# Moving four w2 lower halves to GpSimd, batch 6's routing into the FFN, and three small products to side banks

## What was changed

- The choice, rank and places of the batch before the last (batch 6) leave the last quad and the time right behind it for tiles 0 and 1 of the FFN; its `send` goes to tile 2, and the padding of the experts' lists, which waits for the places, behind the load of tile 4's rows.
- `add_b_out` of the last batch, which waits for the `send` two batches back, goes from the last quad (`gq == 3`) to the first one (`gq == 0`) of that batch.
- GpSimd subtracts w2 chunks 4, 7, 10 and 13 of 16; VectorE keeps 12. ScalarE makes w2's upper halves behind the last `out_high`.
- In the last batch ScalarE does three copies out of PSUM that VectorE did (`v1a`, `v1b`, `tf`), and VectorE's w1 chunks are put at other places of its order.
- TensorE does part of the last output product before the transposes of the last quad, part before its `attend`; the transposes of the first two tiles' rows go before that `attend` too.
- Three small products (`rk0`, `tf`, `lg`) leave the ring of two PSUM banks for the score banks 2 and 3, with semaphores of their own (`side_done`, `side_free`).

```diff
-        rk6_ps = banks[2]
+        rk6_ps = banks[4]
+        xt_first_ps = banks[2:4]
...
+        STEP_OF = {"rk0": 0, "tf": 2, "lg": 3}
+        SIDE = [(b, name) for b in range(B) for name in ("rk0", "tf", "lg") if b >= (2 if name == "rk0" else 1)]
+
+        def side(b, name):
+
+            return s_ps[2 if name == "rk0" else 3], side_done, side_free, SIDE.index((b, name))
+
+        def ring(b, name):
+            jb = job(b, name)
+            return bank_of(jb), m_done, m_free, jb
+
+        def sides_before_scores(n):
+
+            b, gq = divmod(n - 1, 4)
+            return sum((c, STEP_OF[name]) <= (b, gq) for c, name in SIDE)
+
+        def xt_bank(n):
+
+            return xt_first_ps[n] if n < 2 else xt_ps[n % 2]
...
+        W2_POOL = (4, 7, 10, 13)
...
-            sp.wait_ge(run_done, 1)
-            for e in range(E):
-                row = sp.value_load(run_i[0:1, e:e + 1], min_val=0, max_val=ROWS - PAD)
-                pad(bass.ds(row, PAD), PAD)
-
             for n in range(NG - 2):
                 sp.wait_ge(xfg_done, n + 1)
                 sp.wait_ge(idx_done, n + 1)
                 load_rows(n + 2, n % 2)
+                if n == 2:
+                    sp.wait_ge(run_done, 1)
+                    for e in range(E):
+                        row = sp.value_load(run_i[0:1, e:e + 1], min_val=0, max_val=ROWS - PAD)
+                        pad(bass.ds(row, PAD), PAD)
...
-                if gq == 3 and last:
+                if gq == 0 and last:
                     add_b_out(b)
...
+                if n == 2:
+                    send(B - 2)
...
-            send(B - 2)
             pool.wait_ge(b2_in, 16)
             pool.wait_ge(pv_done, NQ)
             tile_x(0, 0, 0)
+            for c in W2_POOL:
+                pool.wait_ge(f2_hi_done, c + 1)
+                lo = ffn_chunk(w2_lo, c)
+                g.tensor_tensor(lo, lo.bitcast(F32), ffn_chunk(w2_hi, c).bitcast(F32),
+                                ALU.subtract).then_inc(f2_lo_done, 1)
             expert_tiles(step, pool)
...
+            def v_evacuate_act(jb, hf, kt):
+                act.wait_ge(m_free, jb)
+                act.wait_ge(m_done, jb + 1)
+                c = (hf * TB + kt) * CH
+                a.activation(v_sb[:, c:c + CH], bank_of(jb), ACT.Copy).then_inc(m_free, 1)
+
+            def xf_evacuate_act(site, split):
+                bank, done, freed, c = site
+                act.wait_ge(xt_done, split)
+                act.wait_ge(freed, c)
+                act.wait_ge(done, c + 1)
+                a.activation(xt_f[:, :], bank[:, :], ACT.Copy).then_inc(freed, 1)
...
+                if last and gq == 2:
+                    v_evacuate_act(job(b, "v1a"), 1, 0)
...
+                if last and gq == 2:
+                    v_evacuate_act(job(b, "v1b"), 1, 1)
+                    xf_evacuate_act(side(b, "tf"), B)
...
             quads(body)
-            w2_high(0, 4)
-            out_high(NQ - 1)
...
             xg_evacuate(0, 0)
             xg_evacuate(1, 1)
-            w2_high(4, 12)
+            out_high(NQ - 1)
+            w2_high(0, 12)
...
-            W1_EARLY = {0: (), 1: (), 2: (6, 7), 3: (10,)}
+            W1_EARLY = {0: (), 1: (), 2: (6,), 3: ()}
...
+                    if c in W2_POOL:
+                        continue
...
+                if gq == 2 and last:
+                    w1_low(7)
...
                 if gq == 3 and last:
-                    w1_low(11)
+                    w1_low(10, 11)
...
                         logits(side(b, "lg"))
-                        choose(job(b, "lg"))
+                        if not last:
+                            choose(side(b, "lg"))
...
             w1_low(12)
-            dve.wait_ge(rk6_done, 1)
-            link(v.tensor_copy(rkc[:, :], rk6_ps[:, 0:2 * TB * E]))
-            places(B - 2)
-            v.tensor_copy(run_i[:, :], run[:, :]).then_inc(run_done, 1)
+            xg_low(0, 0)
+            xg_low(1, 1)
             w1_low(13)
             out_low(NQ - 1)
-            xg_low(0, 0)
-            xg_low(1, 1)
             w1_low(14, 15)
...
                     w2_low(10, FCH)
+                    choose(side(B - 1, "lg"))
                 if n == 1:
+                    dve.wait_ge(rk6_done, 1)
+                    v.tensor_copy(rkc[:, :], rk6_ps[:, 0:2 * TB * E]).then_inc(rk6_free, 1)
+                    dve.wait_ge(rk6_free, 1)
+                    places(B - 2)
+                    v.tensor_copy(run_i[:, :], run[:, :]).then_inc(run_done, 1)
...
                 pe.wait_ge(m_free, qk_job(n, k) + 1)
+                if k == 1 and n > 0:
+                    wait(pe, side_free, sides_before_scores(n))
...
+            def project_out_part(t, a, z):
+
+                pe.wait_ge(m_free, job(B, f"out{t}") - 1)
+                return project_out_pairs(job(B, f"out{t}"), t, 1, a, z)
...
+                if not more:
+                    project_out_part(0, 0, HP - 4)
+                    project_out_part(1, 0, HP - 4)
                 transpose_p(n, 0)
                 transpose_p(n, 1)
...
                 else:
-                    pe.wait_ge(m_free, job(B, "out0"))
-                    project_out_pairs(job(B, "out0"), 0, 1, 0, HP - 4)
-                    rank(B - 2, rk6_ps).then_inc(rk6_done, 1)
+                    pe.wait_ge(ol_done, n)
+                    project_out_part(0, HP - 4, HP - 2)
+                    project_out_part(1, HP - 4, HP - 2)
+                    x_in_tile(0, 0)
+                    pe.wait_ge(side_free, side(b, "lg")[3] + 1)
+                    x_in_tile(1, 1)
...
-            x_in_tile(0, 0)
-            x_in_tile(1, 1)
-            project_out_pairs(job(B, "out0"), 0, 1, HP - 4, HP - 2)
-            project_out_pairs(job(B, "out1"), 1, 1, 0, HP - 2)
             pe.wait_ge(ol_done, NQ)
...
+                if n == 1:
+                    pe.wait_ge(ysb_done, 1)
+                    rank(B - 2, rk6_ps).then_inc(rk6_done, 1)
+                if n == 2:
+                    pe.wait_ge(rk6_free, 1)
```

More of the change, by code:

```diff
@@ L200, in attention_and_routed_ffn @@
         m_done, m_free = sem("m_done"), sem("m_free")
-        rk6_done = sem("rk6_done")
+        side_done, side_free = sem("side_done"), sem("side_free")
+        rk6_done, rk6_free = sem("rk6_done"), sem("rk6_free")
         var_done, rstd_done, xn_done = sem("var_done"), sem("rstd_done"), sem("xn_done")
@@ L243, in attention_and_routed_ffn @@
         FIRST = ("qa0", "qb0", "pc", "qa1", "qb1", "px", "qa2", "v1a", "qb2", "v1b", "qa3", "v0a", "qb3", "v0b")
[L244 to L248, removed]
+        SECOND = ("qa0", "out0", "qb0", "pc", "qa1", "out1", "qb1", "px", "qa2", "v1a", "qb2", "v1b",
+                  "qa3", "v0a", "qb3", "v0b")
+        JOBS = ("qa0", "out0", "qb0", "pc", "qa1", "out1", "qb1", "px", "qa2", "v1a", "qb2", "v1b",
+                "qa3", "v0a", "qb3", "v0b")
+        LAST = ("qa0", "out0", "qb0", "qa1", "out1", "qb1", "qa2", "v1a", "qb2", "v1b")
         AFTER = ("out0", "out1", "tf", "lg", "rk")
@@ L260, in bank_of @@
         def bank_of(jb):
-            last = {job(B, "out0"): banks[1][:, :], job(B, "out1"): banks[3][:, :],
-                    job(B, "tf"): banks[5][:, :], job(B, "lg"): banks[5][:, :], job(B, "rk"): banks[4][:, :]}
+            last = {job(B, "tf"): banks[5][:, :], job(B, "lg"): banks[5][:, :], job(B, "rk"): banks[4][:, :]}
             return last[jb] if jb in last else m_ps[jb % 2][:, :]
+        STEP_OF = {"rk0": 0, "tf": 2, "lg": 3}
[10 more added lines that the diff above has]
+            return xt_first_ps[n] if n < 2 else xt_ps[n % 2]
         def weight_slot(c):
@@ L745, in _ @@
             quads(body)
-            w2_high(0, 4)
-            out_high(NQ - 1)
             def xg_evacuate(n, par):
                 act.wait_ge(xgt_ps_done, n + 1)
-                a.activation(xgt_hi[:, par * DC * P:(par + 1) * DC * P], xt_ps[par][:, 0:DC * P],
+                a.activation(xgt_hi[:, par * DC * P:(par + 1) * DC * P], xt_bank(n)[:, 0:DC * P],
                              ACT.Copy).then_inc(xgt_hi_done, 1)
@@ L896, in _, with xf_evacuate, logits, choose @@
             by_expert = lambda tl: tl[:, :].rearrange("p (t e) -> p t e", e=E)
-            def xf_evacuate(jb, split):
+            def xf_evacuate(site, split):
+                bank, done, freed, c = site
                 dve.wait_ge(xt_done, split)
[L900 to L910, removed]
+                dve.wait_ge(done, c + 1)
+                v.tensor_copy(xt_f[:, :], bank[:, :]).then_inc(freed, 1)
+            def logits(site):
+                bank, done, freed, c = site
+                dve.wait_ge(done, c + 1)
+                v.tensor_tensor(by_expert(lgb), bank[:, 0:TB * E].rearrange("p (t e) -> p t e", e=E),
+                                br_c[:, :].unsqueeze(1).broadcast_to((P, TB, E)), ALU.add).then_inc(freed, 1)
+            def choose(site):
+                dve.wait_ge(site[2], site[3] + 1)
```

(83 more changed lines are left out.)

## The computation

```python
x = x + xattn(layernorm(x), ctx)           # 8 batches of 256 tokens, width 256, 16 heads of 64
x = x + routed_ffn(layernorm(x))           # 4 experts, each 256 -> 1024 -> 256

# xattn
q = (layernorm(x) * gamma + beta) @ w_q ; k, v = split(ctx @ w_kv)
attn = softmax(q * SCALE @ k.T) ; out = (attn @ v) @ w_out + b_out ; return out * tanh(gate)
# routed_ffn
top = argmax(x @ Wr + br)                  # one expert for each token
h1 = relu(x @ We1[top] + be1[top]) ; return h1 @ We2[top] + be2[top]
```

## Where the time went without the edit

| what | value |
|---|---|
| time, median of 3 | 560.52 us (559.85 to 561.74) |
| profiled execution: its own time, its span | 560.77 us, 558.8 us |
| busy: TensorE, VectorE, ScalarE, GpSimd | 521.3, 369.3, 304.1, 220.2 us |
| TensorE busy in 60 to 352 us | 59.85 of 60, 79.73 of 80, 79.83 of 80, 71.70 of 72 us |
| TensorE busy in 352 to 400 us (last batch) | 41.39 of 48 us |
| TensorE busy in 400 to 415 and 415 to 430 us (entry of the FFN) | 14.18 and 7.23 of 15 us |
| mean granted clock of TensorE, 415 to 430 us | 0.77 |
| the chain that ended last | TensorE 83%, VectorE 9%, ScalarE 3% |

### Profiler output for the unedited kernel

How to read it: one execution, slowest core, us unless ns; L and a number is a source line. 1 busy time by engine, 2 the same in 40 slices (tenths; PEclk the granted TensorE clock), 3 DMA queues, 4 the chain that set the end, 5 groups by cost and what they waited for, 6 DMA issues and landing times.

```text
span 558.8 us, 11714 instructions
## 1 busy us (share of the span) xinstructions
PE 521.3 (93%) x4202; PEld 454.7 (81%) x4202; DVE 369.3 (66%) x887; ACT 304.1 (54%) x865; POOL 220.2 (39%) x266
## 2 busy tenths in 40 slices
PE   3899999999999999999999999988785989999995
PEld 2778898889889889889888988876665989999994
DVE  3887657666765875675687477689785675555552
ACT  4777766676756667755676665676750111112220
POOL 1254443254453355435344534555421332223331
PEclk9999999999999999999999999999797999999998
DMA  7600062000000000000000000313750111111100
GB/s 269 229 22 1 2 233 88 1 21 1 2 20 20 2 20 21 1 1 21 20 2 20 1 2 12 115 66 114 272 154 0 39 59 39 40 40 39 32 26 11
DMA packets 20614, 29.00 MB, mean 52 GB/s; under 512 B 2383, under 2 KB 17104, under 8 KB 20432
## 3 DMA queue, kind: packets, MB, share of 16 engines
q1 hardware_dynamic: 17792, 19.86, 11.4%
q0 software_dynamic: 1680, 4.22, 2.0%
q10 hardware_dynamic: 1088, 4.19, 2.0%
HBM read 22.06 MB, written 6.60 MB: 51 GB/s over the span
## 4 chain that ended last, share of the span: by engine, by line
PE 83%; DVE 9%; ACT 3%; issue 1%; DMA 1%; POOL 1%; DVEq 0%; POOLq 0%; SPq 0%
PE bank L1234 18%; PE bank L1235 16%; PE bank L1236 16%; PE bank L1300 9%; PE bank L1287 9%; PE bank L1273 8%; PE bank L1444 3%; PE bank L1261 2%; ACT p_sb L647 2%; DVE w_lo L1039 2%; PE bank L1323 1%; DMA w_lo<-in_w_kv 1%; DVE w_lo L1031 1%; DVE t_f L927 1%; POOL p_sb L541 1%
## 5 line engine op out<-in xcount | busy, mean ns | idle before, releaser
L541 POOL TENSOR_TENSOR p_sb<-p_sb,inv_sum 128x512 f32<-128x512 f32 x128 | 132.4, 1048 | 160.9 <-DVE inv_sum L869 160.9
L647 ACT ACTIVATE p_sb<-bank,neg_max 128x256 f32<-128x256 f32 x256 | 118.8, 478 | 36.7 <-DVE neg_max L863 36.7
L655 ACT ACTIVATE pt_sb<-bank 128x512 f32<-128x512 f32 x128 | 70.4, 605 | 61.6 <-PE bank L1287 61.6
L863 DVE TENSOR_REDUCE neg_max<-bank 128x2 f32<-128x512 f32 x128 | 81.3, 679 | 10.0 <-PE bank L1273 9.9
L762 ACT ACTIVATE h1t_hi<-bank 128x512 fp32r<-128x512 f32 x38 | 20.7, 595 | 112.4 <-PE bank L1444 112.4
L858 DVE TENSOR_TENSOR qk_lo_sb<-bank,qk_hi_sb 128x512 fp32r<-128x512 f32 x64 | 44.1, 688 | 54.1 <-ACT qk_hi_sb L642 54.1
L1287 PE MATMUL bank<-ident,p_sb 128*128 128x128 f32 x512 | 69.4, 279 | 7.9 <-DVE o_lo L876 5.3
L1287 PEld LDWEIGHTS bank<-ident,p_sb 128*128 128x128 f32 x512 | 59.7, 145 | 12.3 <-POOL p_sb L541 10.1
L1300 PE MATMUL bank<-pt_sb,v_sb 128*64 128x256 f32 x512 | 62.3, 385 | 0.0
L600 POOL DMA_INDIRECT out_x<-y_sb,idx x19 | 19.1, 1004 | 94.0 <-DVE y_sb L1150 94.0
L647 ACT ACTIVATION_READ_ACCUMULATOR p_sb<-bank,neg_max 128x1 f32 x256 | 54.0, 211 | 0.0
(11 more groups left out here) (173 smaller groups left out, 1373.4 us busy)
## 6 DMA issues: line engine op xcount, KB each, us to landing
w_lo<-in_we ACTq DMA_DIRECT2D x4, 1024.0 KB, 9.1
w_lo<-in_we SPq DMA_DIRECT2D x4, 1024.0 KB, 9.8
xg<-expert_rows SPq DMA_DIRECT2D x19, 129.5 KB, 2.1
c_in<-in_ctx SPq DMA_DIRECT2D x8, 256.0 KB, 2.7
expert_rows<-xn SPq DMA_DIRECT2D x5, 388.5 KB
x_all<-in_x SPq DMA_DIRECT2D x1, 1792.0 KB, 10.4
w_lo<-in_w_kv SPq DMA_DIRECT2D x3, 512.0 KB, 6.9
x_all<-in_be SPq DMA_DIRECT2D x1, 1536.0 KB, 9.2
```

Source lines behind the costliest of these rows:

```text
L541: g.tensor_tensor(pv, pv, rs, ALU.mult).then_inc(norm_done, 1)
L647: last = a.activation(p_sb[:, (h * TB + t) * S:(h * TB + t + 1) * S], s_ps[h][:, t * S:(t + 1) * S], ACT.Exp, bias=neg_max[:, h * TB + t:h ...
L655: a.activation(pt_sb[:, h * TB * S:(h + 1) * TB * S], t_ps[h % 2][:, :], ACT.Copy).then_inc(pt_done, 1)
L863: v.tensor_reduce(neg_max[:, h * TB:(h + 1) * TB], s_ps[h][:, :].rearrange("p (t k) -> p t k", t=TB), AX.X, ALU.max, negate=True).then_inc ...
```

## Forecast, written ahead of the run

The prediction took TensorE as full in the attention's middle, so only 352 to 426 us, where it waits, could change. Terms -3.0 - 1.3 + 3.2 + 0.2, about -0.9 us, gave 559.6 us, range 556.3 to 562.8.

## Timing with the edit

New time over old: 0.9937, so faster.

| what | before | after |
|---|---|---|
| time, median of 5 | 560.52 us (559.85 to 561.74) | 556.94 us (556.57 to 557.64) |
| ratio | | 0.9937, 95% interval 0.9921 to 0.9953 |
| profiled execution: its own time, its span | 560.77 us, 558.8 us | 556.70 us, 554.3 us |

The account below looks back on a forecast made before the run.

Parts of the forecast that it names:

- The side banks would move nothing: Middle of the attention: TensorE is full there, so the side banks should move nothing.
- add_b_out in the first quad of the last batch costs 3.2 us: Last batch: GpSimd stands until 367.4 for a send, second quad's divisions begin at about 372, TensorE's transposes wait: 3.2 us lost.
- The last two quads give 1.3 us: Last two quads: one w1 chunk less ahead of q and k's lower half, one less ahead of row sums: 1.3 us gained.
- VectorE starts the w2 chunks 1.8 us sooner: FFN entry: places of batch 6 gone, most of the last output product done before, in the 3.11 us hole: start 1.8 us sooner.
- Four w2 chunks on GpSimd save 2.4 us, of which 1.2 us come back: FFN entry: four chunks at 0.6 us leave VectorE, 2.4 us; chunks beside GpSimd take 1.32 us each, returning about 1.2 us.
- The later places and the padding cost 0.2 us: Later places of batch 6 and padding behind tile 4's load: perhaps 0.2 us lost.
- The rival, GpSimd busy through the second quad holds up VectorE's plan operations: Second quad: gapless GpSimd holds up VectorE's short plan operations; with the w2 half 563.0 us; slower by over 0.3%: 0.32.
- The rival's other half: w2 chunks: GpSimd's slow VectorE's by as much as they save; with the plan-operation half 563.0 us; slower by over 0.3%: 0.32.

## Afterwards

### Why the prediction came out right in its range, with four of its terms wrong

The prediction was 559.6 us in a range of 556.3 to 562.8; measured were 556.94 us. The range held, but by luck: errors of 3.5 and 4.1 us one way and of 0.5, 1.2 and 2.3 us the other cancel in part. The main cause of the gain is one that the prediction put at nothing: three small products of TensorE no longer wait for a bank of the ring. A larger gain at the end of the attention, 7.2 us, is nearly all given back by the other terms.

- **The side banks would move nothing, as TensorE is full in the middle of the attention: wrong, and the main cause.** TensorE was busy 284.1 of 285 us there, but a recorded matmul of 512 columns lasts 0.39 us while the next can follow after 0.23, so 0.16 us of each wait hides under it, and only 0.86 of 3.5 us shows as idle. In each of six batches TensorE waited 0.28 us ahead of the transposes of the normalised rows and 0.30 us around the router, because the ring of two banks made these small products wait until VectorE had taken the lower half of q and k. On the score banks they don't wait: 3.5 us in the traces. The side banks alone, without the rest of the change, measured 0.9943 of the kernel before (0.9925 to 0.9960). The changed kernel with those two waits put back, and still on the side banks, measured 0.9996 (0.9982 to 1.0009). The waits of the weight loads had shown it before: 3.1 us in six waits ahead of the transposes, 2.3 us in five ahead of the router. The Trainium skill, on the page "Perfetto Trace Analysis" (section "Identifying the Most-Contended Engine"), says that the busy share of matmuls is not a good measure of how close TensorE is to its roofline, and names the busy share of the weight loads as a better one. This trace agrees: matmuls busy 284.1 of 285 us, weight loads 246.5, and 3.5 us to be had.
- **add_b_out in the first quad of the last batch costs 3.2 us: right, 3.67 us.** GpSimd stood 4.34 us until the send had landed, then had 1.3 us of addition and 3.7 us of w1 chunks ahead of the divisions, for which TensorE's transposes waited 3.65 us. The changed kernel with that one line back in the last quad measured 0.9862 of before (0.9831 to 0.9894), about 4.2 us better than the changed kernel. This part gives away about as much as the side banks win.
- **The last two quads give 1.3 us, and VectorE starts the w2 chunks 1.8 us sooner: the mechanism right, the size not; 7.2 us in place of 3.1.** The sum had the w1 chunks that move behind other work, but not the three copies of 0.6 us that leave VectorE for ScalarE, nor a plan operation that GpSimd had held for 1.2 us and now takes 0.2. By the traces, the maxima of the last quad start 2.2 us sooner against the `attend` ahead of them, and that `attend` 1.4 us sooner: 3.6 us in place of 1.3. Another 3.6 us, in place of 1.8, lie between those maxima and the w2 chunks, where the places of batch 6 are gone and TensorE's hole of 3.11 us is filled with part of the output product, as predicted. No run did any of this alone; the shares are read from the traces.
- **Four w2 chunks on GpSimd save 2.4 us, of which 1.2 us come back: wrong, nothing is left.** From VectorE's first w2 chunk to the first down product it is 14.28 us, before 14.30. Two chunks of VectorE beside GpSimd's took 2.77 us in place of 1.29, and its twelve took 9.8 us in all, where sixteen had taken 9.7: the slowing is not 1.2 us but as much as the four chunks saved. TensorE's `up` of the next tile waited 1.58 us for VectorE, before 0.82. With all 16 chunks on VectorE the kernel measured 0.9902 of before (0.9881 to 0.9923), no slower than the changed one. The prediction had the rate right (1.32 us for a chunk beside GpSimd) and then let only two of twelve chunks meet it. The Trainium skill, on the page "SBUF — State Buffer" (section "Who interferes with whom"), says that a VectorE instruction with two inputs in SBUF contends with a GpSimd instruction that reads SBUF; the trace agrees, 2.77 against 1.29 us. VectorE's addition with one input in PSUM kept 0.68 us beside GpSimd.
- **The later places and the padding cost 0.2 us: wrong, the FFN gives back 2.5 us.** 1.35 us of it is the padding: beside its four stores of 388 KB the store of tile 1 took 4.14 us, and the next load of rows waits for the copy of the row indices behind that store. With the padding one tile later that step was back at 8.10 us (changed kernel 9.42, before 8.07), and the next one took 11.20 in place of 8.50, so nothing is won (ratio 0.9958 against 0.9947 for the changed kernel beside it). 0.5 us lies in tile 1, where batch 6's places now are on VectorE; this is read from the trace alone. 0.6 us lies in the first down product, all of whose 24 products ran at the lower of TensorE's two clocks, 18 before. That isn't the change: in kernels with the same waits ahead of it, the number was 13, 18 and 24.
- **The rival, GpSimd busy through the second quad holds up VectorE's plan operations: it happened and cost nothing of its own.** Six of them took 0.86 to 1.21 us each after, where five of those had taken about 0.2 before, but VectorE still waited 2.14 us for ScalarE behind them. The rival's other half, that the w2 chunks slow VectorE's by as much as they save, came true. Its 563.0 us had no sum behind it: with nothing saved by those chunks the prediction's own terms add up to 560.8 us.

The terms as forecast were 0, +3.2, -3.1, -1.2 and +0.2 us, together -0.9; measured between marks of the two traces, -3.5, +3.7, -7.2, 0.0 and +2.5, together -4.5, where the medians differ by 3.6.

### What to carry to other kernels

A busy share of TensorE near 100% doesn't say that there are no waits: look at the starts of the instruction behind a long matmul, and at the waits of the weight loads, before calling a stage full. Small products that share a short ring of banks with large ones inherit the wait for the bank; a bank that stands idle at that moment takes it away without making anything faster. When an operation is moved up in an engine's order, ask what it waits for and what stands behind it: a wait of 4.3 us for a DMA on GpSimd took 3.7 us from the kernel.

### What was not expected of the hardware

With VectorE and GpSimd both subtracting w2 chunks with both inputs in SBUF, a chunk took VectorE up to 1.4 us in place of 0.6, and GpSimd 1.28 to 1.56 us. Two of GpSimd's w1 chunks took 1.26 us each (at 377.15 us) while VectorE read from PSUM. So VectorE lost most. Moved from one to the other, that work saved nothing here.

A tiny cast of VectorE (128x4) waited through three GpSimd instructions in a row and took 4.11 us, and it ended 0.03 us after the last of them; with GpSimd idle it took 0.27 us. It got no turn between the three. It was so in each of the three traces where it stood beside those chunks (4.11, 4.12 and 4.11 us).

After the wait for w2, TensorE's clock doesn't come back at the same distance. Granted clock in the first down product and around it, before (0.50 would be the lower level, 1.2 GHz, throughout; 1.00 the upper, 2.4 GHz):

```profile
417.00:425.00 8.00, 0.53 (x3) 0.09 (x1) 8.00 (x15) 1.69 (x4) 0.00 (x0) 0.84 0.00 0
425.00:430.00 5.00, 4.71 (x25) 4.74 (x26) 0.16 (x1) 0.00 (x0) 0.00 (x0) 0.58 0.00 0
```

And after (columns: stretch, its length, busy us and count of PE, PEld, DVE, ACT, POOL, then granted clock, DMA share, GB/s):

```profile
411.00:418.00 7.00, 0.86 (x4) 0.38 (x2) 7.00 (x12) 2.15 (x5) 2.91 (x3) 0.70 0.06 19
418.00:423.50 5.50, 5.25 (x24) 5.28 (x25) 0.86 (x6) 0.00 (x0) 0.00 (x0) 0.50 0.00 0
```

In both traces the clock fell in the wait (7.76 us before, 6.39 after). Of the 24 products behind it, 18 ran at the lower level before and all 24 after. It would be easy to blame the change, with which the hole ahead of that wait grew from 0.82 to 1.58 us. The other traces don't bear this out. The changed kernel measured again, and the one with later padding, had 24 too. But with `add_b_out` back in the last quad it was 18, and with the ring's waits back it was 13, both behind the same two holes (1.6 and 6.4 us):

```profile
414.78 0.55 PE L1290 MATMUL bank<-w_hi,h1t_hi 128*128 x1 [6.39 <-DVE w_lo L1089]
...
424.30 0.55 PE L1290 MATMUL bank<-w_hi,h1t_hi 128*128 x1 [6.41 <-DVE w_lo L1089]
```

And the kernel with the side banks alone had 24 behind a wait of 7.56 us, about that of the kernel before. Each is one traced execution. From the first product to tile 0's sum they took 4.40 to 5.50 us, so a difference of up to 1.1 us at this place says nothing of a change; what decides it stays open.
